# Softplus attention on rows turned without their deviation

### Which function is being tuned?

```python
def _layernorm(x, axis=-1, eps=1e-05):
    m = jnp.mean(x, axis=axis, keepdims=True)
    v = jnp.var(x, axis=axis, keepdims=True)
    return (x - m) / jnp.sqrt(v + eps)

def _L0_attn_ref(x, w_qkv, w_proj, b_proj):      # 16 heads of 8, causal
    qkv = jnp.einsum('btc,fc->btf', x, w_qkv)
    ...
    scores = jnp.einsum('bhqd,bhkd->bhqk', q, k) * hs ** (-0.5)
    p = jax.nn.softplus(scores)
    p = p * p
    p = p * causal
    attn = p / (jnp.sum(p, axis=-1, keepdims=True) + 1e-09)
    out = jnp.einsum('bhqk,bhkd->bhqd', attn, v)
    ...
    return jnp.einsum('btc,oc->bto', out, w_proj) + b_proj
...
x = x + _L0_xattn_ref(ctx_1024, _layernorm(x, axis=-1), ...)
x = x + _L0_attn_ref(_layernorm(x, axis=-1), L0_attn_w_qkv, L0_attn_w_proj, L0_attn_b_proj)
```

### What does the change do?

`LN_A`, the layer norm ahead of the Softplus attention, joins the deferred ones. `xs` is turned by a product with the identity, and a second product into the same bank subtracts the mean of each row. What leaves the bank is centred but not divided by the deviation. The missing factor of a key row is put into the scale of Softplus, that of a value row into the copy of the values, and that of a query column into the mask: a product of the broadcast `lrs` with the identity spreads the deviations over the columns of all partitions, VectorE multiplies them with `hmask` into `hmask_rows`, and the queries are multiplied with that. `negident` grows to 128 x 128. Seven of TensorE's warming products are gone from the start of the attention, the causal terms of the last group stand directly ahead of its scores, and the addition of `bproj` comes after the mask.

```diff
--- before.py
+++ after.py
@@ -179,7 +179,7 @@
               + ["g_hT", "g_log", "g_h0", "g_h2", "g_h1", "g_t0", "g_t1", "g_t2", "g_t3", "g_t4", "g_y"])
 TAIL_NUMBER = {name: n for n, name in enumerate(TAIL_FILLS)}
 LN_A, LN_F, LN_C, LN_E, LN_Z, LN_Z2, LN_G = range(7)
-DEFERRED = (LN_F, LN_C, LN_E)
+DEFERRED = (LN_A, LN_F, LN_C, LN_E)
 
 
 def build(nc, A, out):
@@ -310,7 +310,7 @@
         centred = sb("centred", [R, P])[:, :]
         covariance = sb("covariance", [R, 2])
         rc = sb("rc", [R, HA])
-        negident = sb("negident", [R, R])
+        negident = sb("negident", [P, P])
         tern = [sb("tern1", [P, 3, FE]), sb("tern2", [P, 3, E + 1])]
 
         d_con = sem("constants_loaded")
@@ -368,6 +368,7 @@
         signalled = ["a_q", "a_k", "a_s0", "a_s1", "a_s2", "a_s3", "a_o", "f_log", "g_log", "x_s0", "x_s1", "e_s0", "e_s1", "e_s2", "e_s3"] + [f"{w}{i}" for w in ("f_h", "g_h") for i in range(4)]
         read = {name: sem(f"{name}_read") for name in TAIL_FILLS if name not in signalled}
         a_mask = sem("a_queries_masked")
+        a_rows = sem("a_query_deviations_ready")
         a_soft = sem("a_softplus_ready")
         a_square = sem("a_softplus_squared")
         a_keys = sem("a_keys_ready")
@@ -810,12 +811,17 @@
 
             def centred_turn(name, row, added, which):
 
+                n = row.shape[0]
                 tl = start(name)
-                pe.wait_ge(read[added], 1)
-                mm(tl[:, 0:R], row, ident[0:R, 0:R], True, False)
-                keep_warm(1, 256)
+                if added is None:
+                    mx_wait_done(pe, ("y", NQ - 1, 1))
+                else:
+                    pe.wait_ge(read[added], 1)
+                mm(tl[:, 0:n], row, ident[0:n, 0:n], True, False)
+                if added is not None:
+                    keep_warm(1, 256)
                 pe.wait_ge(ln_mean, DEFERRED.index(which) + 1)
-                full(mm(tl[:, 0:R], lmv[0:R, 0:1].to_broadcast([R, P]), negident[:, :], False, True))
+                full(mm(tl[:, 0:n], lmv[0:n, 0:1].to_broadcast([n, P]), negident[0:n, 0:n], False, True))
 
 
             def causal_terms(g):
@@ -825,17 +831,15 @@
             turn(0, 1)
             keep_warm(1)
             turn(1, 2)
-            keep_warm(5)
-            mx_wait_done(pe, ("y", NQ - 1, 1))
+            pe.wait_ge(c_neg, 1)
+            centred_turn("a_hT", xs[:, :], None, LN_A)
             for g in range(ROW_GROUPS - 1):
                 causal_terms(g)
-            pe.wait_ge(h_ready, 1)
-            full(pe.transpose(start("a_hT")[:, 0:P], h, ident))
-            keep_warm(2)
             pe.wait_ge(read["a_hT"], 1)
             pe.wait_ge(d_wsq, 16)
             full(mm(start("a_q")[:, 0:R], wT[:, 0, :], hT[:, 0:R]))
-            causal_terms(ROW_GROUPS - 1)
+            pe.wait_ge(ln_rstd, LN_A + 1)
+            mm(bank("a_hT")[:, 2 * P:2 * P + R], lrs[0:R, 0:1].to_broadcast([R, P]), ident[0:R, 0:R]).then_inc(a_rows, 1)
             tl_wait_done(pe, setup_fill("bias", 0))
             full(mm(start("a_k")[:, 0:P], wT[:, 1, :], hT))
             full(mm(start("a_v")[:, 0:P], hT, wT[:, 2, :]))
@@ -843,6 +847,8 @@
             pe.wait_ge(a_mask, 1)
             for g in range(ROW_GROUPS):
                 rows = slice(32 * g, 32 * g + 32)
+                if g == ROW_GROUPS - 1:
+                    causal_terms(g)
                 full(mm(bank(f"a_s{g}")[:, 0:HG * R], kT[rows, :], W2[rows, 0:HG * R], False, True))
             keep_warm(1)
             pe.wait_ge(read["a_v"], 1)
@@ -1019,7 +1025,7 @@
             keep_warm(4)
             turn(14, 15)
             keep_warm(2)
-            pe.wait_ge(h_ready, 2)
+            pe.wait_ge(h_ready, 1)
             full(pe.transpose(start("g_hT")[:, 0:R], h[0:R, :], ident[0:R, 0:R]))
             keep_warm(2)
             pe.wait_ge(read["g_hT"], 1)
@@ -1239,11 +1245,11 @@
             turn(0, 2)
             softplus_set()
             act.copy(kT, filled(act, "a_k")[:, 0:P]).then_inc(a_keys, 1)
-            act.copy(values_ones[:, :, 0:8],
-                     filled(act, "a_v")[:, 0:P].rearrange("p (h j) -> p h j", j=8)).then_inc(read["a_v"], 1)
+            act.mul(values_ones[:, :, 0:8],
+                    filled(act, "a_v")[:, 0:P].rearrange("p (h j) -> p h j", j=8), lrs[:, 0:1]).then_inc(read["a_v"], 1)
             for g in range(ROW_GROUPS):
                 c = slice(HG * R * g, HG * R * (g + 1))
-                act.activation(W0[:, c], filled(act, f"a_s{g}")[:, 0:HG * R], ACT.Softplus).then_inc(a_soft, 1)
+                act.activation(W0[:, c], filled(act, f"a_s{g}")[:, 0:HG * R], ACT.Softplus, scale=lrs[:, 0:1]).then_inc(a_soft, 1)
 
             exp_set()
 
@@ -1546,15 +1552,18 @@
                 filled(dve, name)
                 done(dve.tensor_copy(dst, src), name)
 
-            norm(LN_A, xs[:, :], h).then_inc(h_ready, 1)
-            dve.wait_ge(h_ready, 1)
+            statistics(LN_A, xs[:, :])
+            copy_out("a_hT", hT, bank("a_hT")[:, 0:P])
+            dve.wait_ge(a_rows, 1)
+            hmask_rows = W2[:, HG * R:2 * HG * R].rearrange("p (h q) -> p h q", h=HG)
+            link(dve.tensor_tensor(hmask_rows,
+                                   bank("a_hT")[:, 2 * P:2 * P + R].unsqueeze(1).to_broadcast([P, HG, R]),
+                                   hmask.unsqueeze(2).to_broadcast([P, HG, R]), ALU.mult))
+            tl = filled(dve, "a_q")
+            dve.tensor_tensor(W2[:, 0:HG * R].rearrange("p (h q) -> p h q", h=HG),
+                              tl[:, 0:R].unsqueeze(1).to_broadcast([P, HG, R]), hmask_rows, ALU.mult).then_inc(a_mask, 1)
             dve.wait_ge(d_rowv, 16)
             dve.tensor_tensor(own, own, bproj[0:R, :], ALU.add)
-            copy_out("a_hT", hT, bank("a_hT")[:, 0:P])
-            tl = filled(dve, "a_q")
-            dve.tensor_tensor(W2[:, 0:HG * R].rearrange("p (h q) -> p h q", h=HG),
-                              tl[:, 0:R].unsqueeze(1).to_broadcast([P, HG, R]),
-                              hmask.unsqueeze(2).to_broadcast([P, HG, R]), ALU.mult).then_inc(a_mask, 1)
             for g in range(ROW_GROUPS):
                 c = slice(HG * R * g, HG * R * (g + 1))
                 dve.wait_ge(a_soft, g + 1)
@@ -1801,7 +1810,7 @@
                     link(pool.tensor_copy(relb3[rows, :], relparts[rows, j, :] if j < 2 else left[rows, :]))
                 pool.tensor_copy(onehotb[:, :], onehot[:, :]).then_inc(c_rel, 1)
                 pool.wait_ge(d_con, 16)
-                pool.tensor_scalar(negident[:, :], ident[0:R, 0:R], -1.0, None, ALU.mult).then_inc(c_neg, 1)
+                pool.tensor_scalar(negident[:, :], ident, -1.0, None, ALU.mult).then_inc(c_neg, 1)
 
             pool.memset(ones[:, :], 1.0)
             pool.memset(minus_one[:, :], -1.0)
```

### Where does the old version spend its time?

How to read it: one execution, slowest core, us unless ns; L and a number is a source line. 1 busy time by engine, 2 the same in 40 slices (tenths; PEclk the granted TensorE clock), 3 DMA queues, 4 the chain that set the end, 5 groups by cost and what they waited for, 6 DMA issues and landing times.

```text
span 212.1 us, 3896 instructions; the slowest of 8 cores (211.0 to 212.1 us)
## 1 busy us (share of the span) xinstructions
PE 200.6 (95%) x1307; PEld 149.7 (71%) x1307; DVE 165.9 (78%) x452; ACT 148.5 (70%) x282; POOL 66.8 (31%) x90
## 2 busy tenths in 40 slices
PE   7989988999999999999999999999999999898993
PEld 2567677688888888888888888888865464675542
DVE  3499959748899789899889899989875456787572
ACT  3448647986689969999879889889726184346540
POOL 3244993299840075620166520000001111100300
PEclk9999999999999999999999999999999999999999
DMA  2999994100000000000067000000040000000000
GB/s 58 262 276 130 267 300 164 43 2 0 0 3 0 0 2 3 0 2 0 0 183 241 0 2 0 5 0 0 0 114 0 0 5 0 0 3 3 0 0 6
DMA packets 7090, 10.99 MB, mean 52 GB/s; under 512 B 768, under 2 KB 4512, under 8 KB 6944
## 3 DMA queue, kind: packets, MB, share of 16 engines
q1 hardware_dynamic: 6640, 10.38, 18.1%
q10 hardware_dynamic: 432, 0.38, 0.7%
HBM read 10.72 MB, written 0.03 MB: 51 GB/s over the span
## 4 chain that ended last, share of the span: by engine, by line
PE 78%; DVE 8%; ACT 5%; DMA 4%; issue 2%; POOL 1%; SPq 0%; POOLq 0%; DVEq 0%; ACTq 0%
PE ps_s L528 26%; PE ps_o L528 24%; PE mx L528 19%; PE setup L528 5%; DMA xf<-in_ctx 4%; DVE stats L1369 2%; ACT wvo L1097 1%; ACT prob L1149 1%; ACT L1174 1%; DVE mv L1375 1%; DVE Ql L1426 1%; DVE xf L1383 1%; POOL lrs L1848 1%; ACT arena L1272 0%; DVE junk L1433 0%
## 5 line engine op out<-in xcount | busy, mean ns | idle before, releaser
L1149 ACT ACTIVATE prob<-ps_s,maskb 128x512 f32<-128x512 f32 x68 | 46.9, 689 | 5.9 <-PE ps_s L528 5.0
L1155 ACT CAST probh<-prob 128x512 fp32r<-128x512 f32 x68 | 42.2, 621 | 9.9 <-PE ps_o L528 7.8
L1433 DVE CUSTOM_DVE_ANT_0 junk<-mx,maskrow 128x512 bf16<-128x512 f32 x64 | 41.8, 688 | 7.4 <-PE mx L528 7.2
L454 POOL TENSOR_TENSOR probl<-prob,probh 128x512 fp32r<-128x512 f32 x25 | 32.2, 1293 | 23.2 <-ACT probh L1155 23.2
L454 DVE TENSOR_TENSOR probl<-prob,probh 128x512 fp32r<-128x512 f32 x42 | 31.2, 746 | 2.6 <-ACT probh L1155 2.3
L528 PE MATMUL ps_s<-Ql,xTh 128*128 128x512 f32 x68 | 27.4, 403 | 0.6 <-ACT prob L1149 0.4
L528 PE MATMUL mx<-xTh,Qh 128*128 128x512 f32 (+1 forms) x80 | 26.5, 392 | 0.4 <-DVE mxs L1433 0.3
L528 PE MATMUL ps_s<-Qh,xTl 128*128 128x512 f32 x68 | 26.8, 394 | 0.0
L528 PE MATMUL ps_s<-Qh,xTh 128*128 128x512 f32 x68 | 26.8, 394 | 0.0
L528 PE MATMUL ps_o<-probl,xh 128*128 128x512 f32 x63 | 25.5, 405 | 0.0
L528 PE MATMUL ps_o<-probh,xl 128*128 128x512 f32 x63 | 24.7, 392 | 0.0
(11 more groups left out here) (358 smaller groups left out, 353.3 us busy)
## 6 DMA issues: line engine op xcount, KB each, us to landing
w2q<-in_w SPq DMA_DIRECT2D x1, 1152.0 KB, 15.7
xf<-in_ctx SPq DMA_DIRECT2D x2, 512.0 KB, 8.5
xf<-in_ctxT SPq DMA_DIRECT2D x1, 1024.0 KB, 6.3
wkT<-in_ctx SPq DMA_DIRECT2D x1, 1024.0 KB, 8.0
wsq<-in_squares SPq DMA_DIRECT2D x1, 652.0 KB, 9.9
prob<-in_swiglu_out SPq DMA_DIRECT2D x1, 576.0 KB, 4.3
arena<-in_Wkv SPq DMA_DIRECT2D x1, 512.0 KB, 12.9
arena<-in_Wout SPq DMA_DIRECT2D x1, 512.0 KB, 13.4
```

What stands on the lines that cost most here:

```text
L454: eng.tensor_tensor(probl[:, n % 3, :], prob[:, n % 3, :], probh[:, n % 3, :].bitcast(F32), ALU.subtract).then_inc(s_pl[low_engine(n)], 1)
L1149: act.activation(prob[:, n % 3, :], ps_s[n % 2][:, :], ACT.Exp, bias=maskb[:, i:i + 1]).then_inc(s_exp, 1)
L1155: act.copy(probh[:, n % 3, :], prob[:, n % 3, :]).then_inc(s_ph, 1)
L1433: mx_done(dve.tensor_tensor_reduce(junk[:, MX_NUMBER[step] % MXB, :], mx[:, :], maskrow[:, 512 * c:512 * c + 512], 1.0, -3.0e38, ALU.add, ...
```

### What were the times without the change?

| | before |
|---|---|
| time, median of 3 (lowest to highest) | 214.61 us (213.70 to 215.07) |
| the profiled execution: its time | 213.85 us |
| the profiled execution: span of its slowest core (of all) | 212.1 us (211.0 to 212.1) |
| granted TensorE clock, all cores | 0.998 to 1.000 |
| busy share PE, DVE, ACT, POOL | 95%, 78%, 70%, 31% |
| chain that ended last: PE, DVE, ACT, DMA | 78%, 8%, 5%, 4% |

### What did the forecast say?

A serial chain of TensorE, VectorE, GpSimd and ScalarE was taken to bound the attention's start. Scores 0.68 us earlier, of which 0.65 us reaches the end: 214.61 - 0.65 = 213.96, predicted as 214.0 us, range 213.1 to 214.8.

### Did it help?

The kernel now needs 1.9% more time.

| | before | after |
|---|---|---|
| time, median of 6 (lowest to highest) | 214.69 us (213.70 to 215.12) | 218.81 us (217.80 to 219.18) |
| ratio after to before, 95% interval | | 1.0192 (1.0152 to 1.0233) |
| the profiled execution: its time | 213.85 us | 218.94 us |
| the profiled execution: spans of the eight cores | 211.0 to 212.1 us | 211.9 to 217.2 us |

The kernel became slower by 1.9%, where it was forecast to become 0.3% faster. The page of the profile after shows where to look: its span, TensorE's row and the granted clock in 40 slices of 5.4 us, and the shares of the chain that ended last.

What follows compares the result with a forecast made beforehand.

Steps and rivals of the forecast that it cites:

- the way to 216.0 us: Attention into next block: TensorE at half clock, products twice as long, about 216.0 us; slower by over 1% given 0.03.
- the gaps around the turn: TensorE at the turn of the rows: with five warming products gone, gaps there might bring half its clock.
- The turn without the deviation: Attention's start: power and normalisation leave the way to the turned rows, whose copy starts at 159.40, 1.01 us earlier.
- The scores: Attention scores: released by the mask at about 161.20 instead of 161.88, 0.68 us gained.
- the new last condition: Ahead of the scores: the mask, no longer the keys, releases them, after two VectorE products of 0.42 us each.
- The later parts cost no more than before: Behind the scores: Softplus with a scale and causal terms moved to the last group add nothing; 0.65 us reaches the end.

### Why was the prediction wrong?

The forecast was 214.0 us, as a gain of 0.65 us; measured were 218.81 us and a loss of 1.9%.

**The main cause is TensorE's clock.** After the change, each of six executions had a core with a mean clock of 0.969 or less, 11 of 48 cores at or below 0.971 in all, and none of 296 in the kernel before. In the execution that was traced, the clock of one core fell from 2.4 to 1.2 GHz just behind 162 us, amid the scores, and returned at about 176 us; this core ended at 217.2 us and its neighbours at 212.0. Since the slowest of eight cores sets the time, one core in eight is enough.

What brings it on is too little work for TensorE in the start of the attention. In the old chain the seven warming products kept the clock up: without them 21 of 32 cores were low, and the kernel took 1.024 of before. The other part of the change that bears on it is the place of the causal terms of the last group, now between the score products. That move alone, with the old chain and the seven kept, left 0 of 72 cores low. In the new chain the seven in their old places did not end the falls: 2 of 24 cores were low. Work in TensorE's 0.50 us wait ahead of the scores did nearly all: with the four score products together again, their last causal terms in that wait and no warming product back, 0 of 72 cores were low and the kernel took 1.0053 of before; with the split kept and two warming products in the wait, 2 of 72; with a third one in the gap before it, 0 of 80. As the split stands in the last two, it isn't what has to go.

**The step that failed is the weight given to this.** The prediction named the way to 216.0 us, half a clock "through this attention and into the next block" for lack of warming products (it counted five; seven are gone), and gave a slowdown of over 1% only 0.03. The mechanism was right, its place, chance and size were not. The prediction looked for the gaps around the turn, where TensorE was busy for 1.94 of 2.00 us between 158 and 160; the gap that mattered was the wait for the mask, ahead of the scores. And the stretch of some 14 us, into the feed-forward behind the attention, cost the core 5.2 us against one at full clock, where the prediction reckoned "some 2 us more than the gain". (Its 216.0 is 2 us on top of the forecast of 213.96; 2 us more than the gain would be 216.6.) A mean over eight cores hides such a fall; the chance had to be taken for the worst of eight. The Trainium skill, TensorE: Matmul & The Clock Gate, section "A second HAM failure mode: psum-queue depth-cycling", tells of a kernel in which TensorE pauses between groups of products "frequently enough that HAM oscillates", between the half and the full rate (HAM is the page's name for what sets that clock). The trace agrees in kind: the clock here knows the same two levels, and between 158 and 162 us, ahead of the fall, TensorE's longest idle time ahead of a product was 0.50 us.

**The turn without the deviation: right.** The rows' copy was to start 1.01 us earlier, as neither the deviation's power nor the normalisation stands ahead of it any more, and started 1.07 us earlier.

**The scores: too much hoped.** They were to start 0.68 us earlier and start 0.26 us earlier. The mask was rightly named as the new last condition, but the products of queries and deviations were taken to be done about 0.5 us behind the copy. VectorE got the spread deviations 0.96 us behind the end of its copy (the row of its first product says so), since the deviations' product starts 0.37 us behind that of the queries, takes 0.43 us itself, and its result has to be handed over.

**"The later parts cost no more than before": wrong, and this alone turned the gain of a full-clock core into a loss.** The prediction put the scaled Softplus and the moved causal terms at nothing; from the first scores to the reciprocal of the row sums it was 3.87 us, against 3.08 before. The four score products use 32 rows each and ran beside one another in 0.70 us. With the causal terms in between, on all 128 rows, the last one starts only when the others have ended. Moved in the kernel before, these terms cost 0.80 us of that way; moved back in the changed kernel, they gave 0.64 us back (3.23 instead of 3.87). The Trainium skill, TensorEngine Tiling (Array Packing), section "Key Properties", says why such a product can't slip in between: "Changing tiling mode (not just tile) drains the TensorE". The trace agrees: the engine of the weight loads stood idle for 0.33 us ahead of that of the causal terms, with nothing to wait for in the profile, and for 0.33 us again where 128-row warming products follow the last scores, before the change too. The move has its reason in the banks. The deviations had been spread into the bank that the last group's scores use, so their causal terms had to wait; spread into the bank of the query product, they need not.

**The scale of Softplus costs too.** One Softplus of 128x256 took 474 ns with the deviation as a scale, and 384 before; four back to back take 0.35 us more from the first start to the last end (1.56 against 1.21, with the score products together). The value copy, now a scaled one, took 367 ns instead of 266. The Trainium skill, ScalarE: Activation LUTs, section "What ACT_TABLE_LOAD costs", says that each pointer operand of one value per partition adds about 93 ns to an instruction; the rows agree, with 90 and 101 ns more.

**What is left of the gain.** With the score products together, full-clock cores end at 211.3 us against 211.4 before. Of the 1.07 us won at the turn, the spread of the deviations and the second product of the mask take 0.8 back ahead of the scores, and another 0.15 goes behind them (3.23 us instead of 3.08 to the reciprocal); that the scale of Softplus takes it is argued from its rows, as no run left the scale out alone. Nothing of size remains, even with most of the long stretches gone: that kernel still took 1.0053 of before.

**What stays open** is how much work of TensorE is enough, and where. In the profiled executions, TensorE was busy between 158 and 163 us, on most full-clock cores, for 4.87 of 5.00 us before, 4.56 with the score products together (0 of 72 cores low) and 4.45 after the change (11 of 48). (Some cores read 0.16 us less, 4.40 with the score products together for one; there the record of one product is missing, four weight loads standing beside three warming products.) So the busy time falls in the order in which the clock gets worse, but the last step of 0.11 us is small beside what it would have to explain, and the kernel with two warming products in the wait had 4.88 and still 2 of 72 cores low. The split, the wait ahead of the scores and the missing seven aren't separated further than the runs above do. Nor is it settled how much the seven products in their old places help in the new chain: 2 of 24 cores were low, in three executions. And the changed kernel as it stands was measured in its own six executions only, not in the same series as its variants; the kernel before was measured beside all of them.

### What carries over to other kernels?

Warming products belong to the budget of a serial stretch. Whoever shortens or reorders such a stretch should ask what TensorE does in each wait that remains, and put warming products directly ahead of that wait, so that they run while it lasts, rather than drop them with the wait that they covered: two there delayed the scores by nothing (on cores at full clock they start 3.37 or 3.38 us behind the start of the statistics with and without). Whoever does so should also look at the clock of every core, since the slowest of eight pays.

A factor that is taken off the critical path must be put back somewhere. Price each place (a spread product, an operand of ScalarE, a mask), and ask whether its buffer is one that something else was waiting for: here the bank chosen for it split four products that ran together, and that cost more than the whole gain of the turn that reached the scores.

### What was not expected of the hardware?

- A core that loses the clock in a stretch of serial small products need not get it back soon, though the page shows TensorE busy all the while: 13.00 of 13.00 us busy between 163 and 176, at half clock, with 71 products against 133 on a core at full clock. The longer durations at half clock fill the gaps in the page without making the work more.
- Cores with the same program and nearly the same busy times part ways: 3.45 of 4.00 us busy between 158 and 162 on cores 1 and 4 of one execution, and one fell and the other did not.
- One product of 256 columns on all 128 rows, put between products of 32 rows, costs far more than its own 0.28 us: 0.80 us until the reciprocal of the row sums, part of it because the last of the four no longer runs beside the others.
- A short stretch at half clock, between 186 and 194 us in a later block, appears on single cores of four of the traced kernels, the old chain with its score products split among them; such a core ended 1 to 3 us behind its neighbours at full clock, and no run here looked for the cause.
